# Sixteen-expert stage: one turn of an expert's 128 + 128 gathered rows instead of two, from the second expert on

## The chip, the core and the metric

The kernel runs on one core of a Trainium2 chip. The metric is the device time of one execution in microseconds (us): 2862.56 us, the median of 3 runs (2862.47 to 2865.04). The profiled execution is a fourth run of the same kernel.

## The reference, cut to what matters

The reference is a chain of six blocks on 4096 tokens of width 256, each added to the residual `x`: a seven-expert feed-forward block, a landmark attention, the seven-expert block again, a sixteen-expert feed-forward block (`_L1_ffn_ref`), a quaternion attention, and the sixteen-expert block again. The change touches the two calls of the sixteen-expert block only:

```python
affinity = _sinkhorn(affinity_logits)                        # 4 batches, 16 experts, 512 tokens
gates, idx = jax.lax.top_k(affinity, CAP)                    # CAP = 64 tokens of a batch per expert
expert_in = take_along_axis(x[:, None], idx[..., None], 2)   # 4 x 64 = 256 rows per expert
h = gelu(einsum('becd,edf->becf', expert_in, w1) + b1)       # 256 -> 1024
expert_out = einsum('becf,efd->becd', h, w2) + b2            # 1024 -> 256
out = out.at[arange(b)[:, None, None], idx].add(gates[..., None] * expert_out)
```

Every expert multiplies 256 gathered rows by its own `w1` (256 x 1024) and `w2` (1024 x 256).

## The kernel before, in words

The class `Ffn1` is one sixteen-expert stage. The program has two of them: the first with `final` false, which also carries the preparation of the quaternion attention (`Consts1`, small pieces strewn in at twelve fixed steps), and the last stage of the program with `final` true. `order()` writes one list of items by hand; every engine walks this same list and issues its own part of each item, so the order on each of the engines' queues is the order of the list, and nothing is planned at run time. Engines meet only at semaphores (`w.wait_ge`).

The list has 64 steps per stage, `k = 4 * e_ + jp`: expert `e_`, quarter `jp` of its hidden width. Products are made at higher precision by three passes: each operand is split in a rounded high part (fp32r) and a low part (the difference), and `mm3` (lines 162 to 164) issues high by high, low by high, high by low. Step `k` contains, in this order:

- `up k`: 12 matmuls of 256 columns into one PSUM bank (TensorE), then on ScalarE two Gelu instructions (line 2389) and the rounding of the hidden values (L2395), then on VectorE their low part (L2455).
- `ws k+4`: two DMAs of weights on SyncE's queue.
- `dn k-1`: 12 matmuls of the quarter before (and two more for the bias, line 2327, where its `jp` is 0). It waits for the low part of L2455.
- `in`: where `jp` is 1, the first half (`bb` 0) of the next expert's rows is turned, where `jp` is 2 the second half (`bb` 1). A half is 128 gathered rows: TensorE turns its two 128 x 128 blocks into a bank (L2303), ScalarE rounds the 256 columns into the tile `XT` (L2378), VectorE subtracts to get their low part (L2449).
- `mh k+2` and `mk k+2`: the weights of two steps ahead, `FW`. ScalarE rounds (L2367) all 1024 columns where `k+2` is 2 or 3 in its expert, or 512 where it is 0 or 1; VectorE makes the low part (L2412), and in the latter case it also rounds the other 512 columns and makes their low part (L2417, L2419).
- where the step closes an expert: `ye`, two scalings of the output rows on VectorE (L2465), and `sc`, two scatter-adds by GpSimd (L2556).

`up k` waits for `mk k` (the weights' low part) and for the turned rows of its expert. The gathers of the rows (`gr`, L2538, GpSimd's queue) are issued two experts ahead, at `jp` 1, into six buffers; the turn of a half waits for its gather. `XT` has two buffers. Six PSUM banks go round a ring: every `up` and every `in` takes the one that was given back longest ago, so four banks of `up` and two of `in` per expert.

Of the kernel before, what the change touches and what calls it, by code (L numbers as in the profile page):

```python
# [239 lines left out]
class Ffn0:  # L240
# [181 lines left out]
    def part(self, it):  # L422
        e_, u, _ = self.units[it[2] // 8]
        return e_, u, it[2] % 8
# [1682 lines left out]
class Ffn1:  # L2107
# [65 lines left out]
    def order(self):  # L2173
        n = self.call
        seq = [self.gate.load] if self.gate else []
        seq += [("b1", n), ("io", n)] + self.front.head(self.gate and self.gate.it)
        seq += [("b1t", n)] + [("ws", n, k) for k in range(5)]
        if self.before:
            seq += [self.before.items[0], self.before.early[0]]
        seq += [("xput", n, b) for b in self.puts] + self.front.rows()  # L2180
        four = len(self.front.bs) == 4
        seq.append(("fill", n, 8 if four else 1))
        for st in self.front.rounds():
            seq += st
            if four and (st[0][3] < 5 and st[0][4] == 11 or st[0][4] == 6):
                seq.append(("fill", n, 1))
            if not four and (st[0][3] == 0 and st[0][4] in (2, 6, 9) or 0 < st[0][3] < 5 and st[0][4]):
                seq.append(("fill", n, 1))
        if self.before:
            seq += self.before.early[1:]  # L2190
        seq += [("mh", n, 0), ("mh", n, 1), ("mk", n, 0), ("at", n), ("topk", n), ("fill", n, 2), ("idx", n)]
        if self.before:
            seq += self.before.angle
        seq += [("b2", n), ("fill", n, 6)]
        seq += [("gr", n, e_, bb) for e_ in range(2) for bb in range(2)]
        seq += [("in", n, 0, 0), ("in", n, 0, 1), ("mk", n, 1)]
        for k in range(64):
            e_, jp = divmod(k, 4)
            if jp == 1 and e_ + 2 < 16:
                seq += [("gr", n, e_ + 2, bb) for bb in range(2)]  # L2200
            seq.append(("up", n, k))
            if k and k + 4 < 64:
                seq.append(("ws", n, k + 4))
            if k:
                seq += self.down(k - 1)[:1]
            if jp and e_ + 1 < 16:
                seq += [("in", n, e_ + 1, jp - 1)] * (jp < 3)
            if k + 2 < 64:
                seq += [("mh", n, k + 2), ("mk", n, k + 2)]
            if k:  # L2210
                seq += self.down(k - 1)[1:]
            if not self.final and k == 59:
                seq.append(("oh", n))
            if not self.final and k == 61:
                seq.append(("xget", n, 0))
            if self.before and k in self.CONSTS1:
                seq.append(self.before.spread[self.CONSTS1.index(k)])
        seq += self.down(63)
        return seq + ([("end", n)] if self.final else [("hot", n, y) for y in range(4)])
# [47 lines left out]
    def pe(self, e, w, it):  # L2267
# [7 lines left out]
        if k == "fill":  # L2275
            c.fill(e, w, 7, it[2])
        elif k == "topk":
            for left in range(6, -1, -1):
                c.fill(e, w, 7, 2)
                w.wait_ge(*p.at("tk", it, left))  # L2280
        elif k == "b1t":
            w.wait_ge(*p.at("gb", ("b1", n)))
            w.wait_ge(*p.at("ident", ("start",)))
            e.transpose(self.pb(it)[:, 0:128], self.B1L[:, :], c.IDENT[:, :]).then_inc(*p.one("b1t"))
        elif k == "at":
            w.wait_ge(*p.at(*self.front.done()))
            for q in range(4):
                ins = e.transpose(self.pb(it)[:, 128 * q:128 * q + 128],
                                  self.A2[:, 2 * q:2 * q + 2].rearrange("p i b e -> p (i b e)"), c.IDENT[:, :])
            ins.then_inc(*p.one("atp"))  # L2290
        elif k == "idx":
            w.wait_ge(*p.at("ixd", it))
            w.wait_ge(*p.at("vd", it))
            for x, v in enumerate((self.VD, self.ID)):
                ins = e.transpose(self.pb(it)[:, 128 * x:128 * x + 128], v[:, :, :].rearrange("p x s -> p (x s)"),
                                  c.IDENT[:, :])
            ins.then_inc(*p.one("ixp"))
        elif k == "in":
            e_, bb = it[2:]
            slot = (2 * e_ + bb) % 6  # L2300
            w.wait_ge(*p.at(f"fe{slot}", ("gr", n, e_, bb)))
            for cc in range(2):
                ins = e.transpose(self.pb(it)[:, 128 * cc:128 * cc + 128], self.GR[slot][:, 128 * cc:128 * cc + 128],  # L2303
                                  c.IDENT[:, :])
            ins.then_inc(*p.one("ax"))
        elif k == "up":
            e_, jp = divmod(it[2], 4)
            fw, xt = self.FW[it[2] % 3], self.XT[e_ % 2]
            w.wait_ge(*p.at("wo", ("mk", n, it[2])))
            w.wait_ge(*p.at("al", ("in", n, e_, 1)))  # L2310
            for jj in range(2):
                for cc in range(2):
                    o_ = 256 * cc + 128 * jj
                    ins = c.mm3(e, self.pb(it)[:, 256 * jj:256 * jj + 256], fw[:, 0, o_:o_ + 128],
                                fw[:, 1, o_:o_ + 128], xt[:, 0, cc, :], xt[:, 1, cc, :], cc == 0, cc == 1)
            ins.then_inc(*p.one("up"))
        elif k == "dn":
            e_, jp = divmod(it[2], 4)
            fw, hh = self.FW[it[2] % 3], self.HH[it[2] % 2]
            w.wait_ge(*p.at("lo", ("up", n, it[2])))  # L2320
            if jp == 0 and e_ >= 2:
                w.wait_ge(*p.at("yev", ("ye", n, e_ - 2)))
            w.wait_ge(*p.at("b2", ("b2", n)))
            for bb in range(2):
                yb, first = self.made(e_, bb)
                if jp == 0:
                    e.matmul(yb, self.B2E[:, e_:e_ + 1].broadcast_to([128, 128]), self.B2H[:, :], start=first,
                             stop=False, skip_group_check=True)
                for jj in range(2):
                    cs = slice(512 + 256 * jj, 768 + 256 * jj)  # L2330
                    ms = slice(256 * jj + 128 * bb, 256 * jj + 128 * bb + 128)
                    ins = c.mm3(e, yb, hh[:, 0, ms], hh[:, 1, ms], fw[:, 0, cs], fw[:, 1, cs], False,
                                jp == 3 and jj == 1)
                if it[2] == 63 and bb == 0:
                    ins.then_inc(*p.one("dnh"))
            ins.then_inc(*p.one("dn"))
        elif k == "hot":
            w.wait_ge(*p.at("oh", ("oh", n)))
            w.wait_ge(*p.at("yev", ("ye", n, 15), 1))
            for t in range(2):  # L2340
                o_ = 128 * (2 * it[2] + t)
                ins = e.matmul(self.pb(it)[:, 256 * t:256 * t + 256], self.OH[0:64, o_:o_ + 128], self.YE[1][0:64, 0, :],
                               start=True, stop=True, skip_group_check=True)
            ins.then_inc(*p.one("hp"))

    def made(self, e_, bb):


        if e_ == 15 and bb:
            return self.pb(("dn", self.call, 60))[:, 0:256], True  # L2350
        return self.c.bank(6 + e_ % 2)[:, 256 * bb:256 * bb + 256], bb == 0

    def act(self, e, w, it):
# [17 lines left out]
            e.activation(self.VD[0:64], twice(self.VAL[0:64, :]), ACT.Copy).then_inc(*p.one("vd"))  # L2371
            e.activation(self.VD[64:128], twice(self.VAL[64:128, ::-1]), ACT.Copy).then_inc(*p.one("vd"))
        elif k == "in":
            e_, bb = it[2:]
            w.wait_ge(*p.at("ax", it))
            if e_ >= 2:
                w.wait_ge(*p.at("up", ("up", n, 4 * e_ - 5)))
            e.activation(self.XT[e_ % 2][:, 0, :, 128 * bb:128 * bb + 128],  # L2378
                         self.pb(it)[:, 0:256].rearrange("p (c s) -> p c s", c=2), ACT.Copy).then_inc(*p.one("aa"))
        elif k == "up":  # L2380
            q = it[2]
            w.wait_ge(*p.at("up", it))
# [14 lines left out]
    def dve(self, e, w, it):  # L2397
# [45 lines left out]
        elif k == "idx":  # L2443
            self.select(e, w, it)
        elif k == "in":
            e_, bb = it[2:]
            cs = slice(128 * bb, 128 * bb + 128)
            w.wait_ge(*p.at("aa", it))
            e.tensor_tensor(self.XT[e_ % 2][:, 1, :, cs], self.pb(it)[:, 0:256].rearrange("p (c s) -> p c s", c=2),  # L2449
                            self.XT[e_ % 2][:, 0, :, cs].bitcast(F32), ALU.subtract).then_inc(*p.one("al"))  # L2450
        elif k == "up":
            q = it[2]
            hh = self.HH[q % 2]
# [55 lines left out]
    def pool(self, e, w, it):  # L2509
# [20 lines left out]
        elif k == "gr":  # L2530
# [3 lines left out]
            w.wait_ge(*p.at("ixv", ("idx", n)))  # L2534
            self.stored(w)
            if e_ >= 3:
                w.wait_ge(*p.at("ax", ("in", n, e_ - 3, bb)))
            e.indirect_dma_start(  # L2538
                out=self.GR[slot][:, :], out_offset=None, in_=c.XN,
                in_offset=bass.IndirectOffsetOnAxis(ap=self.IDG.bitcast(U32)[:, bb, e_:e_ + 1], axis=0),  # L2540
# [1139 lines left out]
```

## Time and profile before

| what | value |
|---|---|
| median of 3 runs | 2862.56 us |
| profiled execution, own time | 2869.36 us |
| its span (first to last instruction) | 2867.6 us |
| TensorE busy | 2766.3 us, 96% |
| VectorE busy | 1834.8 us, 64% |
| ScalarE busy | 1633.8 us, 57% |
| GpSimd busy | 551.3 us, 19% |
| chain of work that ended last | TensorE 78%, VectorE 11%, ScalarE 4% |
| first sixteen-expert stage | steps from 1763 to about 1968 us of the span |
| last sixteen-expert stage | steps from 2660 to the end |

Times in the rows are microseconds from the start of the span. In a timeline row the first number is the start, the second the length, then engine, line, operation, what is written and read, and the count; a bracket names the idle time before the instruction and what ended it. Matmuls are pipelined: one of 256 columns is drawn 0.28 us long, and the next one starts 0.12 us after it. So a TensorE that is late by less than its own drawn tail shows as busy; only the distance from start to start tells that it waited.

### The profile page before, as it was taken

To read this page: it belongs to the slowest core of one execution; us is meant where nothing else is said; L and a number is where in the kernel's file an instruction comes from. 1 tells how busy PE (TensorE), PEld (TensorE's weight loads), DVE (VectorE), ACT (ScalarE), POOL (GpSimd) and SP (SyncE) were. 2 spreads that over 40 slices of the span, in tenths; PEclk is the share of its full clock that TensorE was granted. 3 is DMA by queue.
4 is the path that set the end of the run, shared out by engine and by line. 5 is a ranking of instruction groups with operands and counts; after the bars stand their busy time and mean duration, and the time that the engine had idled before them with its cause. 6 is when DMAs were issued, how large, how long until landed. Compare 5 with 4: busy or idle time off the path is not lost.

```text
span 2867.6 us, 56389 instructions
## 1 busy us (share of the span) xinstructions
PE 2766.3 (96%) x23301; PEld 2160.6 (75%) x23301; DVE 1834.8 (64%) x3730; ACT 1633.8 (57%) x2473; POOL 551.3 (19%) x479
## 2 busy tenths in 40 slices
PE   9999999998999999999999988998999999998998
PEld 7888999996777778889999965996343434333998
DVE  8775555548887787755555567887545464436786
ACT  4434454543443455344554433776887888892786
POOL 0002224221000000021323146553000000001454
PEclk9999999999999999999999999999999999999999
DMA  5123333332000022233433253774452252513686
GB/s 169 63 67 115 95 88 84 86 92 70 2 3 24 3 71 82 67 98 87 102 77 93 77 160 119 212 212 118 100 133 52 70 116 80 113 38 119 181 215 149
DMA packets 237312, 279.77 MB, mean 98 GB/s; under 512 B 23267, under 2 KB 218496, under 8 KB 237056
## 3 DMA queue, kind: packets, MB, share of 16 engines
q1 hardware_dynamic: 204992, 229.78, 27.3%
q0 software_dynamic: 30720, 45.85, 8.5%
q8 instruction: 184, 3.01, 0.5%
q10 hardware_dynamic: 1344, 0.53, 0.1%
q14 instruction: 72, 0.59, 0.1%
HBM read 204.58 MB, written 72.88 MB: 97 GB/s over the span
## 4 chain that ended last, share of the span: by engine, by line
PE 78%; DVE 11%; ACT 4%; issue 3%; POOL 2%; DMA 1%; POOLq 0%; DVEq 0%; ACTq 0%
PE PS L162 18%; PE PS L164 17%; PE PS L163 17%; PE PS L3112 13%; PE PS L1081 6%; PE PS L170 2%; POOL ZR L222 1%; DVE SM L194 1%; ACT FW L581 1%; DVE SM L1461 1%; ACT Z L626 1%; PE PS L515 1%; DVE FW L666 1%; PE PS L3205 1%; DVE PROD L654 1%
## 5 line engine op out<-in xcount | busy, mean ns | idle before, releaser
L3262 ACT ACTIVATE P<-PS 128x1024 f32<-128x1024 f32 x512 | 484.5, 1045 | 85.3 <-PE PS L3112 83.4
L162 PE MATMUL PS<-FH,FW 128*128 128x366 f32 (+1 forms) x1408 | 504.5, 358 | 9.3 <-ACT SIL L559 4.7
L164 PE MATMUL PS<-FH,FW 128*128 128x366 f32 (+1 forms) x1408 | 497.7, 353 | 0.0
L163 PE MATMUL PS<-FH,FW 128*128 128x366 f32 (+1 forms) x1408 | 496.9, 353 | 0.0
L567 ACT ACTIVATE FHH<-PROD 128x366 fp32r<-128x366 f32 (+1 forms) x352 | 194.3, 552 | 421.3 <-DVE PROD L654 394.3
L162 PE MATMUL PS<-FW,FHH 128*122 128x256 f32 (+1 forms) x1184 | 338.5, 286 | 1.5 <-DVE FHH L661 1.5
L163 PE MATMUL PS<-FW,FHH 128*122 128x256 f32 (+1 forms) x1184 | 332.4, 281 | 0.0
L164 PE MATMUL PS<-FW,FHH 128*122 128x256 f32 (+1 forms) x1184 | 332.0, 280 | 0.0
L654 DVE TENSOR_TENSOR PROD<-SIL,PS 128x366 f32<-128x366 f32 (+1 forms) x352 | 206.6, 587 | 157.6 <-PE PS L164 137.2
L661 DVE TENSOR_TENSOR FHH<-PROD,FHH 128x366 fp32r<-128x366 f32 (+1 forms) x352 | 208.9, 594 | 147.3 <-ACT FHH L567 145.2
L162 PEld LDWEIGHTS PS<-FH,FW 128*128 128x128 f32 x1408 | 265.5, 189 | 35.4 <-ACT SIL L559 8.4
L164 PEld LDWEIGHTS PS<-FH,FW 128*128 128x128 f32 x1408 | 265.2, 188 | 22.5
L163 PEld LDWEIGHTS PS<-FH,FW 128*128 128x128 f32 x1408 | 265.5, 189 | 19.0 <-issue 1.0
L3112 PE MATMUL PS<-P,V 128*32 128x512 f32 x2048 | 273.4, 606 | 1.3 <-DVE OC L3409 0.3
L666 DVE TENSOR_TENSOR FW<-WST,FW 128x1536 fp32r<-128x1536 f32 x96 | 168.7, 1757 | 138.4 <-ACT FW L581 131.4
L559 ACT ACTIVATE SIL<-PS 128x366 f32<-128x366 f32 (+1 forms) x352 | 180.7, 513 | 124.3 <-PE PS L164 119.5
L879 POOL DMA_INDIRECT xa_scratch<-Z,RV x84 | 139.7, 1664 | 533.5 <-ACT Z L626 481.1
L162 PEld LDWEIGHTS PS<-FW,FHH 128*122 128x122 f32 (+1 forms) x1184 | 219.6, 185 | 5.6 <-DVE FHH L661 2.3
L163 PEld LDWEIGHTS PS<-FW,FHH 128*122 128x122 f32 (+1 forms) x1184 | 219.6, 185 | 2.3
L164 PEld LDWEIGHTS PS<-FW,FHH 128*122 128x122 f32 (+1 forms) x1184 | 219.6, 185 | 0.0
L869 POOL DMA_INDIRECT Z<-zn_scratch,RV x84 | 96.0, 1143 | 515.5 <-DVE RV L843 429.0
L3112 PE MATMUL PS<-S,S 64*128 64x512 f32 x1024 | 193.0, 451 | 1.6 <-DVE S L3403 1.0
(485 smaller groups left out, 5557.0 us busy)
## 6 DMA issues: line engine op xcount, KB each, us to landing
WS<-L_ffn_w_dram SPq DMA_DIRECT2D x256, 256.0 KB
WST<-L_ffn_W_dram SPq DMA_DIRECT2D x168, 256.0 KB
S<-parts_scratch SPq DMA_DIRECT2D x60, 384.0 KB, 7.6
parts_scratch<-PT SPq DMA_DIRECT2D x28, 512.0 KB, 3.8
WST<-L_ffn_W1s_dram SPq DMA_DIRECT2D x40, 256.0 KB
WST<-L_ffn_W3s_dram SPq DMA_DIRECT2D x40, 256.0 KB
WST<-L_ffn_W2s_dram SPq DMA_DIRECT2D x40, 256.0 KB
xa_scratch<-X SPq DMA_DIRECT2D x17, 512.0 KB, 5.1
```

The costliest lines, as they stand in the source:

```text
L162: e.matmul(o, lh, rh, start=start, stop=False, skip_group_check=True)
L163: e.matmul(o, ll, rh, start=False, stop=False, skip_group_check=True)
L164: return e.matmul(o, lh, rl, start=False, stop=stop, skip_group_check=True)
L559: e.activation(self.SIL[:, h, 0:NH], c.bank(2 * self.up_at[it] % 3, NH), ACT.Silu).then_inc(*p.one("sil"))
L567: e.activation(self.FHH[:, s % 2, 0, hs], self.PROD[:, h, 0:NH], ACT.Copy).then_inc(*p.one("hi"))
L654: e.tensor_tensor(self.PROD[:, h, 0:NH], self.SIL[:, h, 0:NH], c.bank((2 * self.up_at[it] + 1) % 3, NH), ALU.mult).then_inc(*p.one("mul"))
L661: e.tensor_tensor(self.FHH[:, s % 2, 1, hs], self.PROD[:, h, 0:NH], self.FHH[:, s % 2, 0, hs].bitcast(F32), ALU.subtract).then_inc(*p.one( ...
L666: e.tensor_tensor(self.fw(q)[:, 1, :], self.WST[:, q % 2, :], self.fw(q)[:, 0, :].bitcast(F32), ALU.subtract).then_inc(*p.one("wo"))
L879: e.indirect_dma_start(out=c.XA, out_offset=bass.IndirectOffsetOnAxis(ap=self.TO.bitcast(U32)[:, 6 * e_ + t:6 * e_ + t + 1], axis=0), in_= ...
L1081: mm = lambda o, l, r, a=True, z=True: e.matmul(o, l, r, start=a, stop=z, skip_group_check=True)
L3112: mm = lambda o, l, r, a=True, z=True: e.matmul(o, l, r, start=a, stop=z, skip_group_check=True)
L3262: e.activation(self.PR[K % 3][:, 2 * jj:2 * jj + 2, :].rearrange("p a b -> p (a b)"), c.pair(2 * ((2 * K + jj) % 3)), ACT.Exp, scale=0.25) ...
```

## The change

From the second expert on both halves are turned in one item, `("in", n, e_, "both")`: at `jp` 1 of the expert before in the final stage, at `jp` 2 in the other. The four transposes go into one bank (columns 256 cc + 128 bb), with one semaphore at their end; ScalarE rounds 512 columns in one instruction and VectorE makes one low part of 512 columns. The first expert keeps its two items. An expert takes five banks of the ring instead of six.

```diff
-            if jp and e_ + 1 < 16:
-                seq += [("in", n, e_ + 1, jp - 1)] * (jp < 3)
+            if jp == (1 if self.final else 2) and e_ + 1 < 16:
+                seq.append(("in", n, e_ + 1, "both"))
...
         elif k == "in":
-            e_, bb = it[2:]
-            slot = (2 * e_ + bb) % 6
-            w.wait_ge(*p.at(f"fe{slot}", ("gr", n, e_, bb)))
-            for cc in range(2):
-                ins = e.transpose(self.pb(it)[:, 128 * cc:128 * cc + 128], self.GR[slot][:, 128 * cc:128 * cc + 128],
-                                  c.IDENT[:, :])
+            e_, which = it[2:]
+            for bb in (0, 1) if which == "both" else (which,):
+                slot = (2 * e_ + bb) % 6
+                w.wait_ge(*p.at(f"fe{slot}", ("gr", n, e_, bb)))
+                for cc in range(2):
+                    o_ = 256 * cc + 128 * bb if which == "both" else 128 * cc
+                    ins = e.transpose(self.pb(it)[:, o_:o_ + 128], self.GR[slot][:, 128 * cc:128 * cc + 128],
+                                      c.IDENT[:, :])
             ins.then_inc(*p.one("ax"))
...
-            e.activation(self.XT[e_ % 2][:, 0, :, 128 * bb:128 * bb + 128],
-                         self.pb(it)[:, 0:256].rearrange("p (c s) -> p c s", c=2), ACT.Copy).then_inc(*p.one("aa"))
+            e.activation(self.XT[e_ % 2][:, 0, :, part], self.turned(it), ACT.Copy).then_inc(*p.one("aa"))
...
-            e.tensor_tensor(self.XT[e_ % 2][:, 1, :, cs], self.pb(it)[:, 0:256].rearrange("p (c s) -> p c s", c=2),
-                            self.XT[e_ % 2][:, 0, :, cs].bitcast(F32), ALU.subtract).then_inc(*p.one("al"))
+            e.tensor_tensor(self.XT[e_ % 2][:, 1, :, part], self.turned(it), self.XT[e_ % 2][:, 0, :, part].bitcast(F32),
+                            ALU.subtract).then_inc(*p.one("al"))
```

`part` is all 256 rows and `turned` all 512 columns where the item is "both". The waits that named a half (`up` of an expert, the gather that reuses a buffer) name the joint item.

## Rows read from the trace of the kernel before

**Rows 1.** Busy time in two stretches of 20 us, one of each stage
```profile
core 0: us, PE busy (x) PEld busy (x) DVE busy (x) ACT busy (x) POOL busy (x), PEclk, DMA share, GB/s
...
1880.00:1900.00 20.00, 20.00 (x169) 19.86 (x168) 16.50 (x26) 15.99 (x29) 10.80 (x9) 1.00 0.82 215
...
2740.00:2760.00 20.00, 20.00 (x167) 19.71 (x166) 16.42 (x28) 16.05 (x30) 12.42 (x8) 1.00 0.80 203
```

**Rows 2.** Timeline of TensorE over one expert of the final stage
```profile
2740.40 0.38 PE L2303 MATMUL PS<-IDENT,GR 128*128 128x128 f32 x2
...
2742.05 0.28 PE L162 MATMUL PS<-FW,HH 128*128 128x256 f32 x1
...
2743.49 0.38 PE L2303 MATMUL PS<-IDENT,GR 128*128 128x128 f32 x2
2743.63 0.36 PE L162 MATMUL PS<-XT,FW 128*128 128x256 f32 x1
...
2745.14 0.28 PE L162 MATMUL PS<-FW,HH 128*128 128x256 f32 x1
...
2746.46 0.28 PE L164 MATMUL PS<-FW,HH 128*128 128x256 f32 x1
2746.71 0.36 PE L162 MATMUL PS<-XT,FW 128*128 128x256 f32 x1
...
2752.75 0.38 PE L2303 MATMUL PS<-IDENT,GR 128*128 128x128 f32 x2
```

**Rows 3.** Timeline of ScalarE over the same expert
```profile
2740.82 0.39 ACT L2378 ACTIVATE XT<-PS 128x256 fp32r<-128x256 f32 x1 [0.37 <-PE PS L2303]
2741.10 1.05 ACT L2367 ACTIVATE FW<-WS 128x1024 fp32r<-128x1024 f32 x1
...
2743.13 0.63 ACT L2395 ACTIVATE HH<-GL 128x512 fp32r<-128x512 f32 x1
2743.91 0.38 ACT L2378 ACTIVATE XT<-PS 128x256 fp32r<-128x256 f32 x1 [0.15 <-PE PS L2303]
2744.19 0.62 ACT L2367 ACTIVATE FW<-WS 128x512 fp32r<-128x512 f32 x1
```

**Rows 4.** Timeline of VectorE over the same expert
```profile
2742.18 1.23 DVE L2412 TENSOR_TENSOR FW<-WS,FW 128x1024 fp32r<-128x1024 f32 x1 [0.52 <-ACT FW L2367]
2743.79 0.69 DVE L2455 TENSOR_TENSOR HH<-GL,HH 128x512 fp32r<-128x512 f32 x1 [0.38 <-ACT HH L2395]
2744.40 0.42 DVE L2449 TENSOR_TENSOR XT<-PS,XT 128x256 fp32r<-128x256 f32 x1
2744.85 0.69 DVE L2412 TENSOR_TENSOR FW<-WS,FW 128x512 fp32r<-128x512 f32 x1
...
2745.91 0.69 DVE L2419 TENSOR_TENSOR FW<-WS,FW 128x512 fp32r<-128x512 f32 x1
```

**Rows 5.** Timeline of TensorE in another stage: four transposes amid matmuls
```profile
47.70 0.60 PE L508 MATMUL PS<-IDENT,Z 128*128 128x128 f32 x4
48.06 0.36 PE L162 MATMUL PS<-FW,FHH 128*128 128x256 f32 x1
```

**Rows 6.** Groups by form: 512 columns from PSUM (count, busy us, mean ns)
```profile
L1396 DVE TENSOR_TENSOR HB<-PS,HB 128x512 fp32r<-128x512 f32 x16 | 10.4, 684 | 3.0 <-ACT HB L1335 3.0
...
L2014 ACT ACTIVATE HT<-PS 128x512 f32<-128x512 f32 x20 | 10.2, 645 | 12.6 <-PE PS L1967 12.6
...
L1335 ACT ACTIVATE HB<-PS 128x512 fp32r<-128x512 f32 x16 | 9.0, 606 | 7.2 <-PE PS L1096 7.2
```

**Rows 7.** Timeline of TensorE, first stage: a stall behind preparation work on VectorE
```profile
1831.65 0.38 PE L2327 MATMUL PS<-B2H,B2E 128*128 128x256 f32 x1 [0.59 <-DVE HH L2455]
```

**Rows 8.** Timeline of ScalarE, first stage, last turn: a preparation piece of 2048 columns
```profile
1946.95 2.00 ACT L2672 ACTIVATE S<-ONES,C 128x2048 fp32r<-128x2048 f32 x1
```

**Rows 9.** Timeline of GpSimd, final stage: the gather of a second half
```profile
2746.74 0.99 POOL L2538 DMA_INDIRECT GR<-xn_scratch,SM  x1 [0.30 <-issue]
```

**Rows 10.** The gathered tile in the final stage from 2670 us on: issue to landing
```profile
DMA to landing us min/median/max: 4.4/4.7/5.4
```

More of the change, by code:

```diff
@@ L2309, in pe @@
             w.wait_ge(*p.at("wo", ("mk", n, it[2])))
-            w.wait_ge(*p.at("al", ("in", n, e_, 1)))
+            w.wait_ge(*p.at("al", ("in", n, e_, "both" if e_ else 1)))
             for jj in range(2):
@@ L2344, in pe, with part, turned @@
             ins.then_inc(*p.one("hp"))
+    @staticmethod
+    def part(it):
+        return slice(0, 256) if it[3] == "both" else slice(128 * it[3], 128 * it[3] + 128)
+    def turned(self, it):
+        cols = 512 if it[3] == "both" else 256
+        return self.pb(it)[:, 0:cols].rearrange("p (c s) -> p c s", c=2)
     def made(self, e_, bb):
@@ L2373, in act @@
         elif k == "in":
-            e_, bb = it[2:]
+            e_, part = it[2], self.part(it)
             w.wait_ge(*p.at("ax", it))
@@ L2445, in dve @@
         elif k == "in":
-            e_, bb = it[2:]
-            cs = slice(128 * bb, 128 * bb + 128)
+            e_, part = it[2], self.part(it)
             w.wait_ge(*p.at("aa", it))
-            e.tensor_tensor(self.XT[e_ % 2][:, 1, :, cs], self.pb(it)[:, 0:256].rearrange("p (c s) -> p c s", c=2),
-                            self.XT[e_ % 2][:, 0, :, cs].bitcast(F32), ALU.subtract).then_inc(*p.one("al"))
+            e.tensor_tensor(self.XT[e_ % 2][:, 1, :, part], self.turned(it), self.XT[e_ % 2][:, 0, :, part].bitcast(F32),
+                            ALU.subtract).then_inc(*p.one("al"))
         elif k == "up":
@@ L2536, in pool @@
             if e_ >= 3:
-                w.wait_ge(*p.at("ax", ("in", n, e_ - 3, bb)))
+                w.wait_ge(*p.at("ax", ("in", n, e_ - 3, bb if e_ == 3 else "both")))
             e.indirect_dma_start(
```

## The prediction, made before the changed kernel ran

> **What bounds the kernel now.** I read the windows first, then one expert on the three engines, then the places where the pattern breaks. TensorE is drawn busy in all of 20 us out of 20 in both stages, ScalarE for 16.0 and VectorE for 16.4 [rows 1]. So freed time on ScalarE or VectorE is worth nothing by itself; only start-to-start distances on TensorE count. An expert takes 2752.75 - 2740.40 = 12.35 us [rows 2], and the first stage has the same beat. In it a train of 12 matmuls takes 1.44 us (2742.05 to 2743.49), and 1.51 where it starts after a turn (2743.63 to 2745.14), so the first matmuls after a turn lose about 0.08. A pair of transposes is followed 0.14 us later by the matmul [rows 2], so a half costs 0.14 + 0.08 = 0.22 us.
>
> One wait hides in that beat. The last matmul before the next expert's first `up` starts at 2746.46; the `up` should follow at 2746.58 and starts at 2746.71 [rows 2]. What came late is the low part of its weights: L2419 ends at 2745.91 + 0.69 = 2746.60, and TensorE goes on 0.11 later [rows 4]. So VectorE is a mere 0.13 us behind there, once per expert, and what delays it further delays the end.
>
> **The change, part by part.** *TensorE's own work.* Four transposes amid matmuls are followed by the matmul after 48.06 - 47.70 = 0.36 us, and that matmul is again drawn 0.36 instead of 0.28 long [rows 5]: 0.36 + 0.08 = 0.44, against 2 x 0.22. Nothing is won or lost. The rest of TensorE's list is the same.
>
> *First stage, joint turn at `jp` 2.* Count from the end of the `dn` behind which the first half was turned (2740.40 in the rows; the beat is the same). Before, the second turn started 3.09 later and the next expert's `up` 6.31 later [rows 2]. Without the first half the joint turn starts at 3.09 - 0.22 = 2.87. From there, T: four transposes end at T + 0.60 [rows 5]; ScalarE starts 0.04 after such an end (2743.49 + 0.38 to 2743.91) [rows 2, 3], T + 0.64, and is free by then, since its hidden-value rounding ended 0.15 before the half [rows 3] and comes 0.21 earlier with T. Rounding 512 columns: 0.61 [rows 6]; VectorE starts 0.03 later, T + 1.28. It starts its next instruction 0.08 before one of 0.69 ends (2743.79 to 2744.40) [rows 4], so behind a low part of 0.68 [rows 6] after 0.61: T + 1.89. The weights' rounding, started when 0.50 of the 0.61 are over (0.10 of the half's 0.38 was covered too), is done by T + 1.76 [rows 3] and not what is late. Then the weights' low parts, 1.75 us from L2412's start to L2419's end (2744.85 to 2746.60) [rows 4], and 0.11 to TensorE: T + 3.75. TensorE itself would be there at T + 0.44 + 2.87 = T + 3.31. It now waits 0.44 where it waited 0.13, and the distance is 2.87 + 3.75 = 6.62 instead of 6.31: **+0.31 us per expert**.
>
> Bounds of that: if the 512-column instructions held the chain up no longer than the 256-column ones do (0.38 and 0.42 [rows 3, 4]), the low part would be past at T + 1.4, the weights ready at T + 3.3, and even the old wait with its refill would go: -0.2. With the dearest row of such an ACT copy, 0.645 [rows 6], and nothing covered behind VectorE's 0.68, it is +0.43. I take 0.31, because the rows with the very shapes and types (606 and 684 ns) are near one end. Of 15 experts 12 pay it. Two have VectorE stalls of preparation work one step later, 0.59 us [rows 7] and another of 0.45; those instructions don't move, so TensorE's delay comes out of the stall. At the last turn 2.00 us of preparation on ScalarE [rows 8] stand behind the first half and set what follows; without that half and the 0.37 us that ScalarE waits for it [rows 3] they start 0.65 earlier, the joint turn gives about 0.45 back: -0.2 (between -0.6 and +0.3). Sum: 12 x 0.31 - 0.2 = **+3.5 us**.
>
> *Final stage, joint turn at `jp` 1.* T is now that `dn`'s end itself. ScalarE rounds at T + 0.64 and turns to the weights (L2367, 1.05) at T + 1.14, done at T + 2.19; before it was 0.42 + 0.28 + 1.05 = 1.75 [rows 2, 3]. VectorE's low part of them, 1.23 [rows 4], ends at T + 2.19 + 0.03 + 1.23 = 3.45, TensorE can go at 3.56. TensorE is there at 0.44 + 2.87 = 3.31: a **new** wait of 0.25 ahead of `up` 4e+3. In exchange the old one goes: behind the second turn's place nothing is left to round, the next weights are ready by about T + 6.3 (Gelu and rounding 0.98 + 0.63 behind T + 2.19, then 0.03 + 0.61 + 1.75 + 0.11 [rows 3, 4]) and TensorE comes at 3.56 + 0.07 + 2.87 = 6.50, against 6.31 + 0.07 before with its refill. **+0.12 us per expert**, 15 x 0.12 = **+1.8 us**. Bounds: -0.1 (rounding held as short as for 256 columns), +0.16 (0.645 again).
>
> *At nothing:* fewer semaphores and instructions on engines with idle time [rows 1]; the ring with five banks per expert, as a bank then comes round after more than an expert.
>
> *A rule against a row.* Each merged pair saves engine time: 2 x 0.38 - 0.61 = 0.15 us on ScalarE and 2 x 0.42 - 0.68 = 0.16 on VectorE [rows 3, 4, 6]. The Trainium skill, VectorE: DVE Perf Modes, section on the TRN2 errata, explains such a saving by a fixed cost per instruction and advises tiles of 512 elements or more; taken as time, that would be some 30 x 0.16 = 4.8 us off. The Trainium skill, Perfetto Trace Analysis, "Optimizing Scalar/DVE Operations", says the opposite for this case: grouping helps an engine that is saturated, and where it is not but makes bubbles on another, instructions should be broken up. The trace agrees with the second, with 16.4 of 20 us on VectorE and its 0.13 us wait on TensorE.
>
> *Sum:* 3.5 + 1.8 = +5.3 us. Against the profiled execution's own 2869.36 us that is 2874.7; it ran 0.24% above the median, so I carry the difference over: 2862.56 + 5.3 = **2867.9 us**, +0.19%. About 0.2%, 5.7 us, is what a measurement of this kernel can tell from no change, so my forecast lies just inside.
>
> **The rivals.** *A, dearer chain (slower).* Same mechanism, but the joint rounding takes 0.645 and nothing of VectorE's 0.68 is covered: 12 x 0.43 + 15 x 0.16 = 7.6, less 0.2: 2869.9 us. It decides from 0.02 us more per expert. [...] *B, gathers late (slower).* In the final stage the second half's rows are needed one step earlier. The gather starts 6.34 us after the first turn [rows 2, 9], the turn that reads it comes 12.47 after it: 6.1 us, against 4.4 to 5.4 for landing [rows 10]. If landing took 7, each expert would wait 0.9 less the 0.25 that it then doesn't wait for weights: 15 x 0.65 = 9.8 on top, 2877.7. It decides from 6.1 us. *C, only the old wait goes in the final stage (not slower).* If ScalarE gets to the weights 0.25 sooner than I have it, the final stage wins 0.13 + 0.07 per expert, -3.0: 2862.56 + 3.5 - 3.0 = 2863.1. Against it: 0.64 and 0.50 are both from rows. *D, the saved engine time reaches TensorE (faster).* The old waits go in both stages: 27 x 0.20 = 5.4, with 0.6 at the last turn 6.0: 2856.6. Only if 512 columns pass as fast as 256, against [rows 6].
>
> **How the numbers follow.** Forecast 0.54 (its own range 2866.3 to 2869.2; 0.41 of it within 0.2%, 0.13 above), A 0.22, B 0.07, C 0.12, D 0.05. Slower 0.13 + 0.22 + 0.07 = 0.42; within 0.2% 0.41 + 0.12 = 0.53; faster 0.05. The range leaves out D, B and the dearest part of A: 2862.5 to 2871.5.
>
> **What would show it.** First stage: the last matmul of a `dn` to the next expert's first `up` 0.56 us apart instead of 0.25, 12 times, a beat of 12.66. Final stage: 0.37 apart ahead of `up` 4e+3, none ahead of the next expert, a beat of 12.47. L2378 at 0.61 and L2449 at 0.68 for 512 columns; four transposes 0.60 drawn. I am wrong if the beat stays at 12.35 or falls in either stage, if the `in` of the final stage waits for a DMA, or if the two preparation stalls keep their 0.59 and 0.45.

## The result: 0.23% slower, and the profile after

The changed kernel takes 2869.15 us (median of 14 runs, 2866.52 to 2873.07) against 2863.14 (14 runs, 2860.28 to 2865.25). The ratio is 1.0023, with a 95% interval of 1.0016 to 1.0030: +6.6 us by the ratio, +6.0 by the medians, where +5.3 was forecast. The interval leaves no room for an unchanged time. The profiled execution took 2871.62 us, its span is 2869.9.

The two profiled spans differ by 2.3 us only. The first stage's first transposes start at 1760.73 us in the profile of before and at 1756.61 after; in the eleven profiles of the experiments they start between 1755.6 and 1757.8. What lies ahead of them is not touched by the change, so the profile of before had some 4 us of its own there, and stages have to be compared by their own lengths. From where the first half used to be turned in the first expert to the last wait of the stage (the `dn` of step 63), the first stage takes 196.1 us before and 200.25 after (1766.69 to 1966.94), +4.2; from the first regular turn, the final one takes 192.04 and 194.50 (2666.12 to 2860.62), +2.5. Together 6.7.

Windows of the changed kernel, to set beside [rows 1] (the first lies 80 us earlier in the same stage): TensorE is no longer drawn busy all of the time.

```profile
1800.00:1820.00 20.00, 19.75 (x166) 19.58 (x165) 16.32 (x26) 15.70 (x28) 9.96 (x7) 1.00 0.78 214
2740.00:2760.00 20.00, 19.77 (x165) 19.43 (x164) 16.69 (x25) 15.34 (x29) 10.70 (x8) 1.00 0.82 203
```

TensorE in one expert of the first stage and, below, of the final one (start, length, instruction; compare [rows 2]):

```profile
1807.68 0.60 PE L2305 MATMUL PS<-IDENT,GR 128*128 128x128 f32 x4
1808.04 0.36 PE L162 MATMUL PS<-XT,FW 128*128 128x256 f32 x1
...
1811.40 0.36 PE L162 MATMUL PS<-XT,FW 128*128 128x256 f32 x1 [0.25 <-issue]
...
1820.31 0.60 PE L2305 MATMUL PS<-IDENT,GR 128*128 128x128 f32 x4
...
2741.16 0.60 PE L2305 MATMUL PS<-IDENT,GR 128*128 128x128 f32 x4
2741.51 0.36 PE L162 MATMUL PS<-XT,FW 128*128 128x256 f32 x1
...
2744.35 0.28 PE L164 MATMUL PS<-FW,HH 128*128 128x256 f32 x1
2744.74 0.36 PE L162 MATMUL PS<-XT,FW 128*128 128x256 f32 x1
...
2747.69 0.28 PE L162 MATMUL PS<-XT,FW 128*128 128x256 f32 x1
...
2753.68 0.60 PE L2305 MATMUL PS<-IDENT,GR 128*128 128x128 f32 x4
```

The first stage's beat here is 1820.31 - 1807.68 = 12.63 us, the final one's 2753.68 - 2741.16 = 12.52; both were 12.35. [rows 2] show that for the final stage; in the first stage, before, two first halves and the `up` between them stood so:

```profile
1795.51 0.38 PE L2303 MATMUL PS<-IDENT,GR 128*128 128x128 f32 x2
...
1801.82 0.36 PE L162 MATMUL PS<-XT,FW 128*128 128x256 f32 x1
...
1807.85 0.38 PE L2303 MATMUL PS<-IDENT,GR 128*128 128x128 f32 x2
```

In the first stage the next expert's `up` starts 3.72 after the transposes (forecast 3.75). In the final one `up` 4e+3 follows the last matmul after 0.39 instead of 0.12, a wait of 0.27 that was not there, and the next expert's `up` (2747.69) no longer waits. Who is late stands on the other engines. VectorE in the first stage, and then ScalarE and VectorE in the final one (for [rows 3, 4]):

```profile
1808.95 0.69 DVE L2458 TENSOR_TENSOR XT<-PS,XT 128x512 fp32r<-128x512 f32 x1 [0.28 <-ACT XT L2389]
1809.56 0.68 DVE L2422 TENSOR_TENSOR FW<-WS,FW 128x512 fp32r<-128x512 f32 x1
1810.15 0.42 DVE L2427 CAST FW<-WS 128x512 fp32r<-128x512 f32 x1
1810.61 0.69 DVE L2429 TENSOR_TENSOR FW<-WS,FW 128x512 fp32r<-128x512 f32 x1
...
2743.37 1.23 DVE L2422 TENSOR_TENSOR FW<-WS,FW 128x1024 fp32r<-128x1024 f32 x1 [0.26 <-ACT FW L2378]
```

```profile
2741.80 0.60 ACT L2389 ACTIVATE XT<-PS 128x512 fp32r<-128x512 f32 x1 [0.59 <-PE PS L2305]
2742.29 1.05 ACT L2378 ACTIVATE FW<-WS 128x1024 fp32r<-128x1024 f32 x1
```

VectorE waits 0.28 us for the joint rounding, and the weights' low part behind it ends at 1810.61 + 0.69 = 1811.30; TensorE goes on at 1811.40. In the final stage the rounding stands ahead of the weights' own on ScalarE; their low part ends at 2744.60, `up` starts at 2744.74.

Not every beat of the first stage is 12.63: of its twelve without a preparation stall six are 0.07 to 0.21 longer, 0.8 us together. In all six, GpSimd is still issuing the first of a step's two gathers when the weights' cast (L2427) starts, and starts the second just behind the start of their low part (L2429). VectorE and GpSimd in such a beat:

```profile
1874.03 0.54 DVE L2427 CAST FW<-WS 128x512 fp32r<-128x512 f32 x1
1874.60 0.75 DVE L2429 TENSOR_TENSOR FW<-WS,FW 128x512 fp32r<-128x512 f32 x1
```

```profile
1873.32 1.01 POOL L2547 DMA_INDIRECT GR<-xn_scratch,SM  x1 [0.30 <-issue]
1874.63 0.99 POOL L2547 DMA_INDIRECT GR<-xn_scratch,SM  x1 [0.30 <-issue]
```

The cast takes 0.54 instead of 0.42, the low part 0.75 instead of 0.69. Lying side by side is not enough, though. In the beat of 12.63 shown above, GpSimd issues its gathers beside the same instructions, but the first issue has ended when the cast starts at 1810.15, and both take their usual time:

```profile
1809.14 1.01 POOL L2547 DMA_INDIRECT GR<-xn_scratch,SM  x1 [0.30 <-issue]
1810.45 0.99 POOL L2547 DMA_INDIRECT GR<-xn_scratch,SM  x1 [0.30 <-issue]
```

### The profile page after: what moved, and what is told of

Same layout as the page of the kernel before. It is cut to its first block, busy times and chain, and to the rows that moved or that the text cites. A ratio compares the mean times of both kernels' runs of the same rounds, so it can differ in the third digit from the quotient of the medians.

```text
span 2869.9 us, 56329 instructions
## 1 busy us (share of the span) xinstructions
PE 2766.8 (96%) x23301; PEld 2159.9 (75%) x23301; DVE 1833.8 (64%) x3700; ACT 1630.3 (57%) x2443; POOL 541.1 (19%) x479
## 4 chain that ended last, share of the span: by engine, by line
PE 78%; DVE 11%; ACT 4%; issue 3%; POOL 2%; DMA 1%; SPq 1%; POOLq 0%; DVEq 0%; ACTq 0%
PE PS L162 18%; PE PS L164 17%; PE PS L163 17%; PE PS L3121 13%; PE PS L1081 7%; PE PS L170 2%; POOL ZR L222 1%; ACT FW L581 1%; DVE SM L194 1%; DVE SM L1461 1%; ACT Z L626 1%; PE PS L515 1%; DVE FW L666 1%; PE PS L3214 1%; POOL out_dram L2565 1%
```

## The experiments

The theory (L) is the forecast's: weights of two steps ahead are late, because the turn's longer rounding and low part stand ahead of them. P is that the joint turn costs TensorE itself, G that the gathers do.

**One stage at a time.** The joint turn in the first stage alone, and in the final one alone:

```diff
-            if jp == (1 if self.final else 2) and e_ + 1 < 16:
-                seq.append(("in", n, e_ + 1, "both"))
+            if not self.final:            # the other kernel: if self.final, with jp == 1
+                seq += [("in", n, e_ + 1, "both")] * (jp == 2 and e_ + 1 < 16)
+            elif jp and e_ + 1 < 16:
+                seq += [("in", n, e_ + 1, jp - 1)] * (jp < 3)
...
```

(The waits that name the joint item are changed to match.)

> Joint turn in the first stage alone; the final stage as before. Theory L (what costs is that the weights' low part on VectorE comes later behind the longer rounding of 512 columns): first stage beats of 12.63 to 12.84 us as in the changed kernel, final stage 12.35; the whole +3.5 to +4.2 us over before. Rival P (four transposes in one stretch, or the single bank, cost TensorE itself): the cost is the same in either stage, +3.0 us here. Rival G (the gathers, needed sooner in the final stage, are what costs): about 0 here.

> Joint turn in the final stage alone, at jp 1. L: beat 12.52 there, a wait of 0.27 ahead of up 4e+3, +1.8 to +2.6 us over before. P: +3.0. G: the whole +6, with a DMA named ahead of the transposes.

First alone: ratio 1.0012 (1.0003 to 1.0021), +3.4 us, with final-stage beats of 12.35 and the same longer ones in the first stage as in the changed kernel. Final alone: 1.0009 (1.0000 to 1.0019), +2.6 us, final beats 12.52, first stage 12.35, no DMA wait. The two make 6.0. The times alone don't part L from P; the beats do, 12.63 and more in one stage and 12.52 in the other. Summed from the second expert's turn to the last, they are 4.2 us over before in the first stage and 2.3 in the final one, where P has 3.0 in each. G falls too: no regular turn waits for a DMA in either kernel, and by the beats the first stage costs more, where the gathers have more time.

**One place, two banks.** On the kernel before, both halves' items next to each other:

```diff
-            if jp and e_ + 1 < 16:
-                seq += [("in", n, e_ + 1, jp - 1)] * (jp < 3)
+            if jp == (1 if self.final else 2) and e_ + 1 < 16:
+                seq += [("in", n, e_ + 1, bb) for bb in range(2)]
```

> Both halves are turned in one place (jp 2 in the first stage, jp 1 in the final one), but as before in two banks, with two roundings and two low parts of 256 columns. The first rounding then starts 0.42 behind the turn's start and runs beside the second pair of transposes. L: the second rounding starts at T + 0.70, the weights' rounding at T + 0.98, the weights are ready at T + 3.49 in the first stage (wait 0.18, beat about 12.40) and at T + 3.40 in the final one (wait 0.09, beat about 12.31 to 12.36): 0 to +1 us over before. P by place: +6 as in the changed kernel.

Ratio 1.0010 (1.0001 to 1.0019), +2.9 us, more than expected. The beats are 12.40 to 12.41 in the first stage where VectorE keeps its usual times, 12.49 to 12.70 in seven where its work is lengthened beside GpSimd's issue of a gather (six) or of a scatter-add (one), and 12.36 to 12.42 in the final one (12.29 in the first of it). One expert of the first stage on TensorE, then the roundings on ScalarE and the weights' last low part on VectorE:

```profile
1781.87 0.60 PE L2303 MATMUL PS<-IDENT,GR 128*128 128x128 f32 x4
...
1785.35 0.36 PE L162 MATMUL PS<-XT,FW 128*128 128x256 f32 x1
...
1794.27 0.60 PE L2303 MATMUL PS<-IDENT,GR 128*128 128x128 f32 x4
```

```profile
1782.28 0.66 ACT L2378 ACTIVATE XT<-PS 128x256 fp32r<-128x256 f32 x2 [0.15 <-PE PS L2303]
```

```profile
1784.56 0.69 DVE L2419 TENSOR_TENSOR FW<-WS,FW 128x512 fp32r<-128x512 f32 x1
```

The two roundings take 0.66 us together, more than the joint one's 0.60, but the first starts 0.41 behind the turn's start instead of 0.64, and the weights are ready 0.24 us sooner after the turn (T + 3.38 instead of T + 3.62). In beats that nothing disturbs the place costs 0.05 us per expert, and the single bank with its single 512-column rounding the other 0.22 and 0.12; bank and rounding were not varied apart. With the disturbed beats the place alone comes to 1.6 us in the first stage and 0.4 in the final one, from the second expert's turn to the last. Four transposes stand in one stretch in both kernels, so TensorE's part is not what costs.

**The low part twice.** VectorE first writes the same difference to a tile that nothing reads:

```diff
+            if it[3] == "both":
+                e.tensor_tensor(self.AT[0][:, :].rearrange("p (c s) -> p c s", c=2), self.turned(it),
+                                self.XT[e_ % 2][:, 0, :, part].bitcast(F32), ALU.subtract)
...
```

> The changed kernel with VectorE's low part of the joint turn made twice (the first into a tile that nothing reads). L: in the first stage VectorE's queue is what is late, so each expert pays the whole 0.61: beat 13.24. In the final stage the weights' low part waits for ScalarE's rounding until T + 2.2; the doubled low part ends issuing at T + 2.49, so only 0.27 is paid: beat about 12.79. Together 12 x 0.61 + 15 x 0.27 = 11 us over the changed kernel. Rival P: VectorE has idle time, 16.4 of 20 us, and it costs nothing.

Ratio 1.0072 (1.0057 to 1.0088): 2882.97 us, 13.8 over the changed kernel by the medians, where the turns of the two stages add up to 11.2 (186.24 us from first to last instead of 178.82, and 178.98 instead of 175.17), the 11 us that were expected; the other 2.6 us are not accounted for. TensorE in the first and the final stage:

```profile
1809.12 0.60 PE L2305 MATMUL PS<-IDENT,GR 128*128 128x128 f32 x4
...
1813.44 0.35 PE L162 MATMUL PS<-XT,FW 128*128 128x256 f32 x1 [0.85 <-issue]
...
1822.35 0.60 PE L2305 MATMUL PS<-IDENT,GR 128*128 128x128 f32 x4
...
2699.01 0.60 PE L2305 MATMUL PS<-IDENT,GR 128*128 128x128 f32 x4
...
2702.85 0.36 PE L162 MATMUL PS<-XT,FW 128*128 128x256 f32 x1 [0.36 <-DVE FW L2422]
...
2711.77 0.60 PE L2305 MATMUL PS<-IDENT,GR 128*128 128x128 f32 x4
```

The beats are 13.23 and 12.76: +0.60, all of the added 0.61, in the first stage, +0.24 in the final one, where ScalarE's lateness covers the rest. VectorE's idle time doesn't help. This is the plainest evidence for L, and it shows which engine is late in which stage.

**The weights first.** On the changed kernel, and then on the kernel before with its two halves, the weights' items ahead of the turn:

```diff
+            if k + 2 < 64:
+                seq += [("mh", n, k + 2), ("mk", n, k + 2)]
             if jp == (1 if self.final else 2) and e_ + 1 < 16:
                 seq.append(("in", n, e_ + 1, "both"))
-            if k + 2 < 64:
-                seq += [("mh", n, k + 2), ("mk", n, k + 2)]
```

> The changed kernel, with the rounding and low part of the weights of two steps ahead put in front of the joint turn in the list, so that ScalarE and VectorE do them first. L: the weights are no longer behind the turn, neither the new wait nor the old 0.13 us wait is left, the beat falls to 12.16 to 12.20 in both stages, and the time is 4 to 5.5 us below before (10 to 11 below the changed kernel). P: no gain on the changed kernel. A third outcome: XT is late for the next expert's first up, with a wait on L2458 there.

> The kernel before with its two halves in their places, and only this changed: the rounding and low part of the weights of two steps ahead stand in front of the half in the list. Theory L (the wait is VectorE's: whatever stands last on it, behind the hidden values' low part, is late for the next expert's first up): the weights are no longer late, the second half's low part of 256 columns is the last thing and comes at T + 2.61 + 0.42 + 0.11 = T + 3.14 against 3.09 for TensorE, a wait of 0.05 where the kernel before has 0.13; beat 12.24 to 12.30 in both stages, 1 to 3 us below before. Rival P (the joint turn itself costs): same order of gain as the same move gave with the joint turn, -2 to -4.

Joint: 0.9996 (0.9986 to 1.0005), 1.1 us below before, with an interval that includes an unchanged time. TensorE in the first and the final stage:

```profile
1781.78 0.60 PE L2305 MATMUL PS<-IDENT,GR 128*128 128x128 f32 x4
...
1784.97 0.28 PE L164 MATMUL PS<-FW,HH 128*128 128x256 f32 x1
1785.21 0.35 PE L162 MATMUL PS<-XT,FW 128*128 128x256 f32 x1
...
1794.12 0.60 PE L2305 MATMUL PS<-IDENT,GR 128*128 128x128 f32 x4
...
2695.26 0.60 PE L2305 MATMUL PS<-IDENT,GR 128*128 128x128 f32 x4
...
2698.45 0.28 PE L164 MATMUL PS<-FW,HH 128*128 128x256 f32 x1
2698.57 0.28 PE L162 MATMUL PS<-XT,FW 128*128 128x256 f32 x1
...
2707.43 0.60 PE L2305 MATMUL PS<-IDENT,GR 128*128 128x128 f32 x4
```

In the final stage both waits are gone and the beat is 12.17 (but for one of 12.65, in which VectorE's work is lengthened beside a gather's issue): the order of two items was worth 0.35 us per expert. In the first stage the third outcome came, in part: `up` waits 0.12 and the beat is 12.34, so the expected 4 to 5.5 us were not reached. The weights are in time, but XT's low part is now last on VectorE:

```profile
1783.77 0.69 DVE L2429 TENSOR_TENSOR FW<-WS,FW 128x512 fp32r<-128x512 f32 x1
1784.38 0.68 DVE L2458 TENSOR_TENSOR XT<-PS,XT 128x512 fp32r<-128x512 f32 x1
```

It ends at 1785.06, TensorE goes on at 1785.21. With two halves: 0.9998 (0.9989 to 1.0007), so the expected 1 to 3 us can't be told from no gain; beats 12.30 and 12.28 (expected 12.24 to 12.30), with a wait of 0.07 on the second half left. So with the weights first the joint turn is 0.04 us worse per expert than the halves in the first stage and 0.11 better in the final one: what made it dear was what stood behind it.

**The other places.** The final stage's turn at `jp` 2 as well, and the first stage's at `jp` 1 with the weights first (twice timed):

```diff
-            if jp == (1 if self.final else 2) and e_ + 1 < 16:
+            if jp == 2 and e_ + 1 < 16:   # the other kernel: jp == 1, behind the weights' items
```

> The changed kernel with the joint turn at jp 2 in the final stage too, as in the first one. L: the final stage's beat goes from 12.52 to 12.63, and to 12.75 or more where a gather's issue runs beside L2427; 1.6 to 3.5 us over the changed kernel, +8 to +9.5 over before. Rival P or G: jp 2 leaves the gathers a step more time and the final stage is as fast as before or faster.

> Joint turn at jp 1 in both stages, with the weights' rounding and low part ahead of it. The kernel with the weights first at jp 2 / jp 1 showed a beat of 12.33 in the first stage (XT's low part now last, 0.12 late) and 12.18 in the final one (no wait). L: at jp 1 XT has a whole step more, so the first stage falls to 12.18 too: 15 x 0.17 x 2 = 5 us below before, if the preparation stalls don't take it back (they keep their 0.6 and 0.45 or grow by 0.2). Rival G: at jp 1 the gathers of the first stage, behind preparation pieces on GpSimd, land late, and the transposes wait for a DMA.

> The kernel with the joint turn at jp 1 in both stages and the weights ahead of it, once more, beside the one with earlier gathers: by its beats 4 us below before, by its first timing 2.0 (between 4.6 below and 0.6 above). L: 2 to 4.5 below.

At `jp` 2 in both stages: 1.0030 (1.0020 to 1.0041), +8.6 us, final beats 12.62 to 12.68 and three of 12.73 to 12.75, as expected. At `jp` 1 in both with the weights first: 0.9993 (0.9984 to 1.0002) and, the second time, 0.9990 (0.9981 to 0.9999), 2859.39 us beside 2862.81 of before. TensorE's turns in the two stages, from the second:

```profile
1777.84 0.60 PE L2305 MATMUL PS<-IDENT,GR 128*128 128x128 f32 x4
...
1790.03 0.60 PE L2305 MATMUL PS<-IDENT,GR 128*128 128x128 f32 x4
...
2706.08 0.60 PE L2305 MATMUL PS<-IDENT,GR 128*128 128x128 f32 x4
...
2718.25 0.60 PE L2305 MATMUL PS<-IDENT,GR 128*128 128x128 f32 x4
```

12.19 and 12.17, the beat without any wait, in both stages. No turn waits for a DMA, but for one in the final stage of the first profile (0.3 us). It is the best version here: 0.10% under before by its second timing, whose interval just excludes an unchanged time (that of the first does not), and 0.33% under the changed kernel by the ratios. The 5 us expected of the first timing did not come: in its profile the first stage takes 1.3 us less than before and the final one 2.0, since the preparation stalls grow (0.78, 0.64 and 0.95 us, where before they were 0.59, 0.45 and 0.91), a few beats of the first stage are 12.3 to 12.4, and the one with the DMA wait is 12.75.

**The gathers' issue.** The changed kernel, and then the best version, with the gathers a step earlier:

```diff
-            if jp == 1 and e_ + 2 < 16:
+            if jp == 0 and e_ + 2 < 16:
                 seq += [("gr", n, e_ + 2, bb) for bb in range(2)]
```

> The changed kernel with the gathers of two experts ahead issued one step earlier, ahead of the scatter-adds. In the changed kernel seven beats of the first stage are 0.1 to 0.2 us longer than 12.63, and in each of them a gather's issue on GpSimd runs beside L2427 (0.46 to 0.56 instead of 0.42) and L2429 (0.74 to 0.77 instead of 0.69). If GpSimd's issue is what lengthens them: these go, all undisturbed beats are 12.63, about 1 us less than the changed kernel; within noise in time, plain in the beats. Rival (the lengthening comes from elsewhere): the same seven or so remain.

> Joint turn at jp 1 in both stages, weights ahead of it, and the gathers of two experts ahead issued one step earlier, ahead of the scatter-adds. Without the earlier gathers the first stage had beats of 12.17, but five of 12.30 to 12.40, in which GpSimd's issue of a gather ran beside L2427 and L2429 (0.57 and 0.77 instead of 0.42 and 0.69). If that is their cause, at most three longer beats are left, and the time is 4 to 5 us below before. Rival: the scatter-adds now stand where the gathers did and lengthen VectorE's work as much.

On the changed kernel: 1.0022 (1.0012 to 1.0031), no change in time that can be told. Of the turns with a long wait three are left (beats of 12.75 and 12.78, and a wait of 0.35 in a beat with a preparation stall), and just in these a gather's issue still overlaps L2427 (0.45 to 0.48) and L2429 (0.77) of the turn's step. That supports the cause, though not all went. On the best version it missed: 0.9997 (0.9988 to 1.0007), with six beats of 12.30 to 12.59 in the first stage. The rival explains only one of them, in which a scatter-add's issue lies beside a cast of 0.67. In another it is a gather again (0.58 and 0.77). In three it is arithmetic of the preparation on GpSimd, beside which a cast takes up to 0.69 and a low part up to 0.98:

```profile
1912.70 0.69 DVE L2427 CAST FW<-WS 128x512 fp32r<-128x512 f32 x1
1913.42 0.84 DVE L2429 TENSOR_TENSOR FW<-WS,FW 128x512 fp32r<-128x512 f32 x1
```

```profile
1912.46 2.99 POOL L2794 TENSOR_TENSOR BVO<-BVO,BT 128x128 f32<-128x128 f32 x4 [3.45 <-DMA xa_scratch<-YE,SM]
```

In the sixth, of 12.30, VectorE does preparation work of its own.

## Why the prediction was right

The time, 2869.15, lies inside the range, the forecast of +5.3 us against +6.0 to +6.6 measured. The range, 2862.5 to 2871.5, holds the unchanged kernel's 2863.14 too, so the time by itself is a weak test; the beats and the links of the chain are the strong one. The interval of the measured ratio lies on both sides of 1.002, the line to which the forecast had come; it is 0.07% wide to either side, finer than the 0.2% that the forecast took for what a measurement can tell.

- *TensorE neither wins nor loses:* four transposes take 0.36 to the next matmul, as in [rows 5], and with the weights first a beat without waits is 12.17, about the old 12.35 less its wait of 0.13 and the refill of 0.07.
- *First stage:* each link held within 0.03 us: rounding starts at T + 0.64, low part at T + 1.27, the weights' at T + 1.88, `up` at T + 3.72. Beat +0.28 (forecast 0.31). The two preparation stalls shrank, as said, from 0.59 and 0.45 to 0.21 and 0.29. The first took up all of the delay, and its beat stayed at 13.2; the beat of the second went from 13.06 to 13.21 (with the first stage as before, in the kernel with the joint turn in the final stage alone, it is 13.20). The last turn gave 0.2 back, as said.
- *What was mis-sized:* +4.2 instead of +3.5. The sum had the weights' cast at 0.42 always; in six beats a gather's issue lengthened it to 0.43 to 0.55 and the low part to 0.74 to 0.77, on the chain: 0.8 us. The profile of before has such casts as well (0.56 to 0.58, three times in the first stage), but one step later, where the weights have more room: those beats are 12.34 to 12.40.
- *Final stage:* the new wait ahead of `up` 4e+3 is 0.27 (forecast 0.25), the old one is gone. Beat +0.17 against 0.12, as small terms of 0.02 to 0.03 all went one way: +2.5 instead of +1.8.
- *Rivals:* A's dearer rounding did not come (597 ns by the mean of 30); the time is nearer its 2869.9 than the forecast's 2867.9, but for the reason above, not for A's. B fell, no transposes of a regular turn waited for a DMA. C and D fell with the beats. C's outcome, the old wait gone and nothing new, is what the changed order gives in the final stage.
- *The two rules:* the Trainium skill, Perfetto Trace Analysis, "Optimizing Scalar/DVE Operations", had it right (breaking up what makes bubbles on another engine may let work be done sooner): two roundings in one place take 12.41 where one takes 12.63. The changed order shows that breaking up is not the only way, with 12.17 to 12.19 for the joint turn. ScalarE and VectorE did get freer, by 3.5 and 1.0 us over the program, and none of it reached the end.

## What to carry to other kernels

Where one engine is full, look at its start-to-start distances, for a wait shorter than an instruction's drawn tail does not show as idle time; the 0.13 us here was the handle for a loss of 6 us and a gain of 3. Merging two small instructions on an engine that is not the limit lengthens the path from the first input to the last output, and that counts if anything with a deadline stands behind them in the queue. Put what is due first ahead in the queue before changing how it is cut.

## What had not been expected of the hardware

GpSimd's issue of an indirect DMA can lengthen VectorE's work on SBUF. In the two stages of the thirteen profiles, all 414 casts of the weights (128 x 512) with nothing of GpSimd beside them take 0.41 to 0.42 us, and all 744 of their low parts, subtractions of two SBUF tiles, 0.68 to 0.69. Of 352 casts beside a gather's issue, 104 take 0.45 to 0.60; of 771 subtractions, 84 take 0.72 to 0.77, and each of these starts at most 0.06 us ahead of an issue. So it is not enough that the two meet; what in the issue does it is not shown. The Trainium skill, SBUF — State Buffer, section "SBUF: two separate sides", tells of an exclusive lock on a port pair that the two engines share, under which the one that comes second is blocked for the other's whole instruction. That VectorE loses 0.03 to 0.18 us beside issues of 1.0 us, and often nothing, agrees with contention, but, as far as the drawn spans go, not with blocking for all of the instruction.
